# Block numbers of the experts packed eight to a word, and the last batch finished in two halves

**Profile.** The page is one execution under the profiler, slowest core; times in us unless marked ns, Lnnn a source line. Parts: engine busy times, 40 slices in busy tenths (PEclk is TensorE's granted clock), DMA queues, the critical chain, the costliest instruction groups (busy, mean ns, idle before and its releaser), DMA issues.

```text
span 1711.5 us, 36725 instructions
## 1 busy us (share of the span) xinstructions
PE 1307.4 (76%) x11615; PEld 694.5 (41%) x11615; DVE 1241.1 (73%) x3063; ACT 891.3 (52%) x1478; POOL 224.9 (13%) x250
## 2 busy tenths in 40 slices
PE   2373563549999999999999999999997257869670
PEld 2242332323434343434344343434343156758560
DVE  5666757468889888988898888888887853336353
ACT  1133242346666666666666666666664245536451
POOL 4300000000000000000000000000000335440302
PEclk8575666669999999999999999999998578989885
DMA  5300000021212122121212121212120255231111
GB/s 173 156 1 1 0 1 0 1 57 27 57 31 46 36 45 43 37 45 36 52 25 57 31 57 25 57 31 57 25 57 12 48 113 104 64 84 42 43 46 46
DMA packets 213647, 80.05 MB, mean 47 GB/s; under 512 B 181794, under 2 KB 208436, under 8 KB 212932
## 3 DMA queue, kind: packets, MB, share of 16 engines
q1 hardware_dynamic: 197316, 64.68, 17.7%
q0 software_dynamic: 4096, 8.40, 1.6%
q10 hardware_dynamic: 12160, 6.03, 1.3%
HBM read 16.91 MB, written 18.35 MB: 21 GB/s over the span
## 4 chain that ended last, share of the span: by engine, by line
PE 59%; DVE 14%; ACT 11%; issue 11%; POOL 1%; DMA 1%; SPq 1%; ACTq 0%; DVEq 0%; POOLq 0%
PE sc L598 14%; PE av L629 13%; PE wk L565 4%; PE wk L605 4%; ACT probs L747 3%; ACT psums L712 2%; PE av L1142 2%; PE sc L1123 2%; PE wk L536 2%; PE av L1140 2%; PE sc L1126 1%; PE wk L537 1%; PE wk L538 1%; DVE bst L398 1%; DVE psums L857 1%
## 5 line engine op out<-in xcount | busy, mean ns | idle before, releaser
L629 PE MATMUL av<-probs,v_rows 128*64 128x512 f32 (+3 forms) x1536 | 330.8, 509 | 26.2 <-ACT probs L747 26.2
L747 ACT ACTIVATE probs<-sc 128x1024 f32<-128x1024 f32 (+3 forms) x384 | 305.8, 805 | 47.4 <-PE sc L598 42.1
L598 PE MATMUL sc<-opq,opk 64*128 64x512 f16 (+3 forms) x2310 | 255.9, 327 | 11.6 <-ACT v_rows L683 10.7
L877 DVE TENSOR_TENSOR psums<-psums,probs 128x1024 f32<-128x1024 f32 (+3 forms) x256 | 219.3, 856 | 12.1 <-DVE rst L427 6.5
L598 PEld LDWEIGHTS sc<-opq,opk 64*128 64x128 f16 x2310 | 79.1, 94 | 270.8 <-issue 160.6
L1419 DVE TENSOR_TENSOR mo_hidden_lo<-mo_hidden,mo_hidden_hi 128x512 f16<-128x512 f32 x92 | 63.4, 689 | 153.2 <-ACT mo_hidden_hi L1230 153.0
L1123 PE MATMUL sc<-mo_sorted,mo_w_h 128*128 128x128 f16 x368 | 86.9, 236 | 62.4 <-issue 62.2
L629 PEld LDWEIGHTS av<-probs,v_rows 128*64 128x64 f32 x1536 | 78.8, 135 | 123.6 <-issue 62.6
L598 PE MATMUL sc<-ramp_s,opb 64*128 64x512 f16 (+3 forms) x770 | 126.1, 324 | 0.0
L1226 ACT ACTIVATE mo_hidden<-sc 128x512 f32<-128x512 f32 x92 | 54.5, 593 | 124.2 <-PE sc L1126 120.6
L440 ACT ACTIVATE v_rows<-x,fac 128x128 f32 (+1 forms) x96 | 38.2, 480 | 139.9 <-DVE fac L434 139.9
(11 more groups left out here) (288 smaller groups left out, 3186.3 us busy)
## 6 DMA issues: line engine op xcount, KB each, us to landing
sorted_rows<-y SPq DMA_DIRECT2D x4, 1472.0 KB, 11.6
expert_rows<-mo_out_rows ACTq DMA_DIRECT2D x20, 256.0 KB, 2.4
stage<-in_L_ffn_W SPq DMA_DIRECT2D x18, 256.0 KB, 2.9
x<-in_L_attn_embeddings SPq DMA_DIRECT2D x4, 512.0 KB, 7.0
out<-x SPq DMA_DIRECT2D x4, 512.0 KB, 3.3
ramp_s<-const_ramp SPq DMA_DIRECT2D x1, 1152.0 KB, 5.9
opq<-rows SPq DMA_TRANSPOSE x66, 3.2
opk<-rows SPq DMA_TRANSPOSE x66, 3.2
```

What stands on the lines that cost most here:

```text
L598: last = pe.matmul(sc[s % 2][:, e * 512:e * 512 + cols], left[half, :], right[half, :], start=n_part == 0, stop=n_part == len(passes) - 1, ...
L629: last = pe.matmul(av[c][e * D:(e + 1) * D, off:HALF], v_rows[u][:, kt, e * D:(e + 1) * D], probs[s % NPROBS][:, e, 0:HALF - off], start=k ...
L747: act.activation(probs[s % NPROBS][:, :, 0:w], sc[s % 2][:, :].rearrange("p (e q) -> p e q", e=2)[:, :, 0:w], ACT.Exp).then_inc(at_exp.sem, 1)
L877: dve.tensor_tensor(total[:, :, off:HALF], base[:, :, off:HALF], p[:, :, 0:HALF - off], ALU.add).then_inc(at_sum.sem, 1)
```

**Timings so far.**

- time, median of 3 runs: 1703.89 us (1703.28 to 1707.2)
- the profiled execution's own time: 1713.34 us
- its span: 1711.5 us
- PE busy: 1307.4 us (76%)
- DVE busy: 1241.1 us (73%)
- ACT busy: 891.3 us (52%)
- POOL busy: 224.9 us (13%)
- chain that ended last: PE 59%, DVE 14%, ACT 11%, issue 11%

**Task.**

```python
flat = x.reshape(-1, 128)                     # x normed, 4 batches of 1024 tokens
probs = softmax(flat @ gate_W)                # 8 experts
topk_w, topk_idx = top_k(probs, 2)
topk_w = topk_w / topk_w.sum(-1, keepdims=True)
out = 0.5 * gelu(flat @ shared_W + shared_b)
for e in range(8):
    h = gelu(flat @ W1[e] + b1[e])            # 128 -> 512
    out = out + combine[:, e:e+1] * (h @ W2[e] + b2[e])
out = layernorm(out) * gamma + beta
x = x + layernorm(out)
```

**Change tried.** The table of block numbers gets a 24th entry. VectorE multiplies the numbers with powers of eight and sums them by eight, so that a batch has three words; TensorE reads three words and takes each number out with a shift and a mask. The constants get the row of powers. In the last batch the gathers go tile by tile, with a semaphore for each half of four tiles (512 rows); the sum, the two norms, the last addition and the store are done for each half.

```diff
             for b in range(B):
                 pe.wait_ge(ro_table, b + 1)
...
-                held = [pe.value_load(block_e[b][0:1, i:i + 1], min_val=0, max_val=NE - 1) for i in range(NB)]
+                packed = [pe.value_load(block_e[b][0:1, n:n + 1], min_val=0, max_val=8 ** 8 - 1) for n in range(3)]
+                held = []
                 for i in range(NB + LAG):
                     if i < NB:
+                        held.append((packed[i // 8] >> (3 * (i % 8))) & (NE - 1))
                         hidden(b, i, held[i])
                     if i >= LAG:
                         outs(b, i - LAG, held[i - LAG])
...
             for k in range(2):
                 for part in range(2):
+                    act.wait_ge(en_fac[k], B + part)
                     end_rows(B - 1, k, part)
...
                     dve.tensor_reduce(block_f, cmp_b, AX, ALU.add).then_inc(st.sem, st.one())
                     dve.wait_ge(st.sem, st.now())
-                    dve.tensor_scalar(block_e[b][:, :], block_f, float(NE - 1), None, ALU.min).then_inc(ro_table, 1)
+                    dve.scalar_tensor_tensor(block_f, block_f, float(NE - 1), cm_octal, ALU.min, ALU.mult).then_inc(st.sem, st.one())
+                    dve.wait_ge(st.sem, st.now())
+                    dve.tensor_reduce(packed_f[:, :], block_f.rearrange("p (w i) -> p w i", i=8), AX, ALU.add).then_inc(st.sem, st.one())
+                    dve.wait_ge(st.sem, st.now())
+                    dve.tensor_copy(block_e[b][:, :], packed_f[:, :]).then_inc(ro_table, 1)
...
+            def stats_half(h, slot, eps, done):
+                dve.wait_ge(st.sem, st.now())
+                for t in range(4 * h, 4 * h + 4):
+                    dve.bn_stats(bst[:, t, :], y_tile(B - 1)(t)).then_inc(st.sem, st.one())
+                dve.wait_ge(st.sem, st.now())
+                for t in range(4 * h, 4 * h + 4):
+                    dve.bn_aggr(mv[:, t, :], bst[:, t, :]).then_inc(st.sem, st.one())
...
+                rsqrt(dve, st, 4, scale)
...
+            def add_half(h):
...
+                dve.wait_ge(ga_half[h], 16 * NT)
+                for k in range(2):
+                    dve.wait_ge(st.sem, st.now())
+                    for t in range(4 * h, 4 * h + 4):
+                        dve.scalar_tensor_tensor(y_tile(b)(t), gath[b % 2][:, k, t, :], wtok[b][:, k, t:t + 1],
+                                                 y_tile(b)(t), ALU.mult, ALU.add).then_inc(st.sem, st.one())
...
-            add_rows(B - 1, 0)
             end(B - 2, 7)
-            add_rows(B - 1, 1)
-            for part in range(8):
-                end(B - 1, part)
+            add_half(0)
+            stats_half(0, 4, 4 * LN_EPS, en_fac[0])
+            add_half(1)
+            stats_half(1, 4, 4 * LN_EPS, en_fac[0])
+            scale_half(0)
+            stats_half(0, 5, LN_EPS, en_fac[1])
+            scale_half(1)
+            stats_half(1, 5, LN_EPS, en_fac[1])
+            final_half(0)
+            final_half(1)
...
+            for t in range(NT):
+                for k in range(2):
+                    pool.indirect_dma_start(
+                        gath[b % 2][:, k, t, :], None, o_scr[b],
+                        bass.IndirectOffsetOnAxis(ap=slot[b][:, k * NT + t:k * NT + t + 1], axis=0)).then_inc(ga_half[t // 4], 16)
...
+            for h in range(2):
+                sp.wait_ge(en_x, B + h)
+                part = slice((B - 1) * TB + h * HALF, (B - 1) * TB + (h + 1) * HALF)
+                sp.dma_start(out[B - 1][h * HALF:(h + 1) * HALF, :].rearrange("(t p) c -> p t c", p=P),
+                             x[:, part].rearrange("p (t c) -> p t c", c=C)).then_inc(s_store, 16)
```

More of the change, by code:

```diff
@@ L126, in constants @@
     upto = np.tril(np.ones((NE, NE), f))
-    nb = 2 * NT + NE - 1
+    nb = 2 * NT + NE
+    octal = np.tile(8.0 ** np.arange(8), nb // 8).astype(f)
     blk = np.broadcast_to(np.arange(nb, dtype=f)[:, None], (nb, NE))
-    c["route"] = np.broadcast_to(np.concatenate([thr.ravel(), upto.ravel(), blk.ravel()]), (P, 2 * NE * NE + nb * NE)).copy()
+    c["route"] = np.broadcast_to(np.concatenate([thr.ravel(), upto.ravel(), blk.ravel(), octal]), (P, 2 * NE * NE + nb * (NE + 1))).copy()
     c["keypos"] = np.arange(P, dtype=f)[:, None].copy()
@@ L264, in mixed_stack @@
         ones16 = sb("mo_ones16", [P, P], F16)
-        cm = sb("mo_route_consts", [P, 2 * NE * NE + (2 * NT + NE - 1) * NE])
+        cm = sb("mo_route_consts", [P, 2 * NE * NE + (2 * NT + NE) * (NE + 1)])
         xn_m = sb("mo_xn", [P, NT, C])
@@ L286, in mixed_stack @@
         slotf = slotf_b[:, :]
-        cmp_bb = sb("mo_cmp", [P, 2 * NT + NE - 1, NE])
+        cmp_bb = sb("mo_cmp", [P, 2 * NT + NE, NE])
         cmp_b = cmp_bb[:, :, :]
-        block_fb = sb("mo_blockf", [P, 2 * NT + NE - 1])
+        block_fb = sb("mo_blockf", [P, 2 * NT + NE])
+        packed_f = sb("mo_packedf", [P, (2 * NT + NE) // 8])
         block_f = block_fb[:, :]
         slot = [sb(f"mo_slot{b}", [P, 2 * NT], U32) for b in range(B)]
-        block_e = [sb(f"mo_block{b}", [P, 2 * NT + NE - 1], I32) for b in range(B)]
+        block_e = [sb(f"mo_block{b}", [P, (2 * NT + NE) // 8], I32) for b in range(B)]
         wtok = [sb(f"mo_wtok{b}", [P, 2, NT]) for b in range(B)]
@@ L295, in mixed_stack @@
         cm_upto = cm[:, NE * NE:2 * NE * NE].rearrange("p (e i) -> p e i", i=NE)
-        cm_block = cm[:, 2 * NE * NE:].rearrange("p (i e) -> p i e", e=NE)
+        cm_block = cm[:, 2 * NE * NE:2 * NE * NE + (2 * NT + NE) * NE].rearrange("p (i e) -> p i e", e=NE)
+        cm_octal = cm[:, 2 * NE * NE + (2 * NT + NE) * NE:]
         moe_consts = [(cm[:, :], k["route"]), (onehot[:, :], k["onehot"]), (below[:, :], k["below"]),
@@ L1048, in mixed_stack @@
         ga_free = sem("mo_gathered_used")
+        ga_half = [sem(f"mo_last_rows_gathered{h}") for h in range(2)]
         en_fac = [sem(f"en_factors{k}_ready") for k in range(2)]
@@ L1201, in end_rows @@
             def end_rows(b, k, part):
-                if part == 0:
+                if part == 0 and b < B - 1:
                     act.wait_ge(en_fac[k], b + 1)
@@ L1370, in route @@
                 else:
-                    dve.tensor_tensor(cmp_b, end_e.unsqueeze(1).broadcast_to([P, NB, NE]), cm_block,
+                    dve.tensor_tensor(cmp_b, end_e.unsqueeze(1).broadcast_to([P, NB + 1, NE]), cm_block,
                                       ALU.is_le).then_inc(st.sem, st.one())
@@ L1453, in moe_dve @@
             end(B - 2, 6)
-            add_rows(B - 1, 0)
-            end(B - 2, 7)
-            add_rows(B - 1, 1)
-            for part in range(8):
-                end(B - 1, part)
+            def stats_half(h, slot, eps, done):
[6 more added lines that the diff above has]
+                dve.wait_ge(st.sem, st.now())
+                dve.tensor_scalar(ve[:, 0:4], mv[:, 4 * h:4 * h + 4, 1], eps, None, ALU.add).then_inc(st.sem, st.one())
+                dve.wait_ge(st.sem, st.now())
+                scale = fac[:, slot, 0, 4 * h:4 * h + 4]
+                rsqrt(dve, st, 4, scale)
+                dve.scalar_tensor_tensor(fac[:, slot, 1, 4 * h:4 * h + 4], mv[:, 4 * h:4 * h + 4, 0], -1.0, scale,
+                                         ALU.mult, ALU.mult).then_inc(done, 1)
@@ new lines, in add_half @@
+            def add_half(h):
+                b = B - 1
+                if h == 0:
+                    dve.wait_ge(ro_gelu, b + 1)
+                dve.wait_ge(ga_half[h], 16 * NT)
+                for k in range(2):
+                    dve.wait_ge(st.sem, st.now())
+                    for t in range(4 * h, 4 * h + 4):
+                        dve.scalar_tensor_tensor(y_tile(b)(t), gath[b % 2][:, k, t, :], wtok[b][:, k, t:t + 1],
+                                                 y_tile(b)(t), ALU.mult, ALU.add).then_inc(st.sem, st.one())
@@ new lines, in half_of, with scale_half @@
+            def half_of(h):
+                return slice((B - 1) * TB + h * HALF, (B - 1) * TB + (h + 1) * HALF)
+            def scale_half(h):
+                rows = y[:, half_of(h)].rearrange("p (t c) -> p t c", c=C)
+                dve.wait_ge(en_rows[0], 2 * (B - 1) + h + 1)
+                dve.tensor_tensor(rows, rows, gam[:, :].unsqueeze(1).broadcast_to([P, 4, C]), ALU.mult).then_inc(st.sem, st.one())
+                dve.wait_ge(st.sem, st.now())
+                dve.tensor_tensor(rows, rows, bet[:, :].unsqueeze(1).broadcast_to([P, 4, C]), ALU.add).then_inc(st.sem, st.one())
@@ new lines, in final_half @@
+            def final_half(h):
+                dve.wait_ge(en_rows[1], 2 * (B - 1) + h + 1)
+                dve.tensor_tensor(x[:, half_of(h)], x[:, half_of(h)], y[:, half_of(h)], ALU.add).then_inc(en_x, 1)
+            end(B - 2, 7)
+            add_half(0)
[6 more added lines that the diff above has]
+            stats_half(1, 5, LN_EPS, en_fac[1])
@@ L1491, in moe_pool @@
             scatter(3)
-            for b in range(1, B):
+            for b in range(1, B - 1):
```

(12 more changed lines are left out.)

**Outcome.** Run time went down by 2.4%.

| | before | after |
|---|---|---|
| time, median of 4 runs | 1705.55 us (1703.28 to 1712.36) | 1665.09 us (1664.09 to 1668.02) |
| the profiled execution's own time, its span | 1713.34 us, 1711.5 us | 1664.48 us, 1662.6 us |
| PE busy | 1307.4 us | 1300.7 us |
| DVE busy | 1241.1 us | 1247.1 us |
| granted clock, mean | 0.875 | 0.899 |

The changed kernel takes 0.9759 of the time before, 95% interval 0.9727 to 0.9791: 40.5 us less by the medians.

What follows compares the result with a forecast made beforehand. TensorE was taken to set the pace inside a batch and to idle at batch boundaries while reading block numbers. Terms 41 + 9 + 4 + 5 - 5 = 54 us, so 1703.9 - 54 = 1650 us, range 1636 to 1672 us.

Steps and rivals of the forecast that it cites:

- The reads at the batch boundaries: Gaps ahead of batches 1 to 3: three register reads in place of 23, at 0.69 us each, give 41 us less.
- Batch 0: Gap ahead of the first batch: reads wait for the block table, sorted rows land soon after; 9 us less.
- The clock: TensorE after boundary gaps: a gap of 2 us should not drop its clock fully; 4 us less in all.
- The halved end: Serial stretch behind the last gather: working in halves takes about 16 us in place of 21, 5 us less.
- Shift and mask: TensorE's stream: block numbers shifted and masked out of words 92 times, unpriced by any row; 5 us allowed as added cost.
- The forecast rival: Each unpacking stalls TensorE like a read, more if repeated per use: 63 us back, about 1708 us; no separate chance given.

**Why the prediction was right, and which of its terms were not.**

I had predicted 1650 us with a range of 1636 to 1672 us; the median is 1665.09 us. Direction, main cause and range held. The gain is 40.5 us and not 54 us, mainly since the cost of the unpacking was set too small (9.6 us) and the gain from the clock was not there (4 us).

**The reads at the batch boundaries (41 us forecast): right.** The main cause of the outcome is that TensorE reads 3 words in place of 23 numbers ahead of a batch. The three boundary gaps shrank from 47.0 to 7.7 us, 39.4 us. With this part of the change alone the kernel took 0.977 of the time before (0.9734 to 0.9805), 39 us less. The forecast took 15.8 / 23 = 0.69 us for a read from the length of the gap. The trace of before splits it, for all 92 reads (ns min/median/max):

```profile
L1156 PEldq TENSOR_LOAD <-mo_block x92: 293/301/847, 1370.2 to 1601.9; - x92
L1156 PEldq FUSED_REGOPS  x92: 146/146/165, 1370.8 to 1602.3; - x92
L1156 PEldq SEQ_ASSERT  x92: 18/18/28, 1371.0 to 1602.5; - x92
```

The load is under half of a read's 0.69 us; the two instructions that follow it on the same line, a fused register operation and an assertion, are recorded with another 0.16 us. The Trainium skill, "DMA: Bandwidth & Descriptors", section "Latency and other measured facts", gives a floor of about 600 ns for a tensor_load; the trace does not bear that out for the instruction alone, with a median of 301 ns (293 ns at least), and has about 0.69 us from one whole read to the next.

**Batch 0 (9 us forecast): 10.7 us, and the reason was wrong.** The forecast held the reads back by the block table and had the sorted rows land only a few us after it. The table of batch 0 was written at 1349.3 us, the first entry in this row of the trace before, and the rows landed 25 us later:

```profile
L1376 DVE TENSOR_SCALAR mo_block<-mo_blockf x4: 176/288/411, 1349.3 to 1484.7; 128x23 int32<-128x23 f32 x4
```

The first read starts only at 1370.2 us. What held the reads was TensorE's own stream: the ranks of batch 1 stand ahead of them, and these are their last matmuls:

```profile
1370.10 0.23 PE L1106 MATMUL wk<-mo_sel,mo_below 128*128 128x64 f16 x1 [3.61 <-DVE mo_sel L1339]
1370.14 0.45 PE L1108 MATMUL wk<-mo_sel,mo_ones 128*128 128x64 f16 x8
```

The gap ended at 1385.8 us, 10.9 us after the sorted rows had landed. With three reads the sorted rows come last, and 0.24 us is left. That the size came out near the forecast is luck.

**The clock (4 us forecast): missed, close to nothing.** The step said that a gap of about 2 us would not drop the clock fully. Batches 1, 2 and 3 still start with a granted clock of 0.50, 0.58 and 0.57 over the 4 us from their first matmul, against 0.52, 0.59 and 0.54 before. Over the first 8 us it is 0.63, 0.79 and 0.79, against 0.77, 0.80 and 0.77. In the gap behind batch 0 the clock was 1.00 until 1430.2 us, was 0.50 at 1430.4 us, ahead of the restart at 1431.2 us, and stayed there until 1437.1 us. In the other two gaps, of 2.69 and 2.38 us, it was 1.00 to the end and fell as the matmuls began again, to 0.50 for about 3.4 us. Such a gap does not always cost it: with the packed numbers alone, one boundary gap of 2.18 us left the clock at 1.00, and that batch took 59.7 us in place of 61.3 us; behind the other two gaps of that kernel, of 2.78 and 2.41 us, the clock fell to 0.50 within 2 us of the restart. The lower of the two levels is 1.2 GHz, and matmuls then start 0.11 us apart. The Trainium skill, "TensorE: Matmul & The Clock Gate", section "Wait — 56ns, not 53.3ns?", has 106.7 ns at the lower level and 55.6 ns at the higher one for 128 columns; the trace agrees, with 0.11 us and 0.055 to 0.065 us.

**The halved end (5 us forecast): right.** From the last landing to the last addition it is 17.3 us in place of 21.2 us (16 in place of 21 were counted), and 0.9 us more comes with the smaller store. The halved end alone gave 5.0 us, ratio 0.9971 (0.9949 to 0.9992).

**Shift and mask (5 us allowed): missed, the largest error.** Two register operations now stand between the last output matmul of a block and the first hidden one of the next. They lengthen that step from 0.12 to 0.32 us, 14.6 us over the 77 such places inside the batches. With five register instructions in place of two (a shift, three masks and a move) the step was 0.59 us and the kernel about 23 us slower than the change. With all of the unpacking moved ahead of the batch, the step was 0.12 us again while each boundary gap grew to 7.3 to 7.6 us, and the kernel took 1670.2 us. So it is the operations, and not work of other engines that moved beside the blocks.

The sum as measured: 39.4 + 10.7 + 5.0 - 14.6 = 40.5 us, with nothing for the clock; the stage alone, from the landing of batch 0's rows to the end, shows 41.2 us. As a check, the four batches, each from its first to its last matmul, grew by 13.8 us together (228.2 to 242.0 us). The two parts measured alone, 39 and 5.0 us, add up to 3.5 us more than the whole change gave. That is within the scatter of the runs. The one restart at full clock is a part of it; for the rest no cause is shown.

The forecast rival, that each unpacking stalls TensorE as long as a read (0.69 us), did not come: it is 0.2 us, and it is not repeated for the uses of a number.

**What to carry to other kernels.**

A gap of the engine that sets the pace, put down to nothing but issue, is worth opening: divide it by the number of register reads in it. Packing values into a word pays where a read costs 0.69 us and a shift and a mask 0.2 us together, but the difference is the gain, not the whole read; price register arithmetic by the distance between such instructions, about 0.1 us, not by the 36 ns recorded for one, and count them in the trace, as a helper can bring one more. Moving the arithmetic to another place in the same stream gained nothing here: with all of it ahead of each batch the stage took 4.9 us longer. Some of it hid only where the engine had to wait anyway: ahead of batch 0, whose rows were still to land, the gap grew by 2.7 us, ahead of the others by 4.6 to 5.0 us.

**What the runs showed of the hardware.**

- A register instruction of TensorE's stream recorded with 29 to 68 ns took 0.10 us from one to the next when 49 stood in a row; two ahead of a matmul added 0.20 us (0.32 less 0.12), five in a chain 0.47 us (0.59 less 0.12).
- A TensorE gap of 2.58 us was enough to go from a granted clock of 1.00 to 0.50, which then lasted until about 1437 us, some 6 us into the batch. After gaps of 2.69 and 2.38 us the clock fell only as the matmuls began again, for about 3.4 us. After a gap of 2.18 us, with the packed numbers alone, it stayed at 1.00.
- Ahead of the changed stage, kernels that are all but the same there differed by up to 10 us between profiles (1365 to 1375 us), with the clock of the first 300 us between 0.69 and 0.74; the later landings go with the lower clock, and what sets it is not shown. A difference of two spans should be taken from the stage that was changed.
